# A four-layer transformer on eight cores: a stream split in two tiles, maxima added on TensorE, free choice of banks, a new order

### What does this kernel compute?

```python
def L0(x, ctx):        # pre-norm
    x = x + attn(ln(x), ln(x)) @ Wo1 + bo1        # self, 512 keys
    x = x + attn(ln(x), ctx) @ Wo2 + bo2          # cross, 77 keys
    h = ln(x) @ Wff1 + bff1                       # gated feed-forward
    lin, g = split(h); return x + (lin * g * sigmoid(1.702 * g)) @ Wff2 + bff2

def L1(src, tgt):      # post-norm; src is ctx
    x = ln(tgt + mha(tgt, tgt))                   # self, 512 keys
    x = ln(x + mha(x, src))                       # cross
    return ln(x + relu(x @ ff_w1 + ff_b1) @ ff_w2 + ff_b2)

def L2(x, ctx):
    return ln(x + attention(x, ctx))              # cross, post-norm

def L3(x, ctx):        # pre-norm; q, k, v and probabilities rounded to 8 bits
    x = x + attn8(ln(x), ln(x))          # self, 512 keys
    x = x + attn8(ln(x), ctx)                     # cross
    a, g = split(ln(x) @ ff_w1 + ff_b1); return x + (a * gelu(g)) @ ff_w2 + ff_b2
```

### What was edited?

Four things change at once. First, between layer 1's self-attention and the keys and values of layer 3, the second stream goes on as two units of 128 tokens (units 2 and 3); the first stream stays whole (unit 0). Second, in the exact self-attentions the turned maxima are accumulated on top of a product of the identity with the queries' rows, and ScalarE copies the sum (`q_shifted`) where VectorE added before. Third, the rings of banks are widened, so that a product takes whichever bank comes free first, and the two streams share the accumulation banks. Fourth, in the three exact cross-attentions both halves of the output are scaled directly out of PSUM on VectorE (`direct`), without ScalarE's copy and GpSimd's multiplication. The estimated durations and the order of all 1,289 steps are replaced (1,356 steps now).

```diff
-RINGS = {"dense": DENSE_BANKS, "first": DENSE_BANKS + SECOND_BANKS + PV_BANKS, "spread pairs": SPREAD_BANKS, "late": DENSE_BANKS + SECOND_BANKS,
-         "pairs": PAIR_BANKS, "any pairs": PAIR_BANKS + SECOND_BANKS[:1], "two pairs": SECOND_BANKS[:1] + PAIR_BANKS, "second": SECOND_BANKS, "last": LAST_BANKS, "pv0": PV_BANKS[:1], "pv1": PV_BANKS[1:]}
+RINGS = {"first": DENSE_BANKS + SECOND_BANKS + PV_BANKS, "late": SECOND_BANKS + DENSE_BANKS + PV_BANKS,
+         "pairs": PAIR_BANKS + SECOND_BANKS[:1] + PV_BANKS[1:], "last": LAST_BANKS + DENSE_BANKS + PV_BANKS[:1],
+         "pv": PV_BANKS + SECOND_BANKS + DENSE_BANKS, "pv0": PV_BANKS, "two pairs": PAIR_BANKS + SECOND_BANKS[:1] + PV_BANKS[1:]}
...
+UNITS = {"L0": (0, 1), "L1": (0, 2, 3)}
+def stream_of(unit):
+    return unit if unit < STREAMS else 1 if unit < STREAMS + TILES else 0
+def tiles_of(unit):
+    return range(TILES) if unit < STREAMS else (unit % TILES,)
+def x_units(unit):
+    return range(X_UNITS if unit < STREAMS else 1)
...
-def direct(g):
-    return g == GROUPS // PAIR - 1
+DIRECT = ("L0c", "L1c", "L2c",)
+def direct(a, g):
+    return a in DIRECT or g == GROUPS // PAIR - 1
...
-    stacked = []
-    for s in both:
-        _, y = attention_norm("L1s", s, x[s], outputs[s])
-        _, y = attention_norm("L1c", s, y, cross_attention("L1c", s, y))
-        y = feed_forward(s, "L1", y, "L1n3")
-        _, x[s] = attention_norm("L2c", s, y, cross_attention("L2c", s, y))
-        stacked += prepare("L3s", s, layer_norm(s, "L3n1", x[s]))
+    stacked, last = [], {}
+    for u in UNITS["L1"]:
+        s = stream_of(u)
+        _, y = attention_norm("L1s", u, x[s], outputs[s])
+        _, y = attention_norm("L1c", u, y, cross_attention("L1c", u, y))
+        y = feed_forward(u, "L1", y, "L1n3")
+        _, last[u] = attention_norm("L2c", u, y, cross_attention("L2c", u, y))
+        stacked += prepare("L3s", u, layer_norm(u, "L3n1", last[u]))
...
+                        added = by_scalar(*args)
+                        if added:
+                            nc.tensor.matmul(bank((kind, args)), ident_bf[:, :], spread[a, "q"][:, g, :, S * s:S * s + S],
+                                             start=True, stop=False)
                         for b in range(PAIR):
                             for u in range(TILES):
                                 i = nc.tensor.matmul(bank((kind, args))[:, S * b + 128 * u:S * b + 128 * u + 128],
                                                      max_cols[:, turn_before(args)[0], u, b, :], ident_bf[:, :],
-                                                     start=True, stop=True)
+                                                     start=not added, stop=not added or (b, u) == (PAIR - 1, TILES - 1))
...
+                    elif kind == "q_shifted":
+                        a, s, g = args
+                        act.wait_ge(*at("max_turned", args))
+                        nc.scalar.activation(spread[a, "q"][:, g, :, S * s:S * s + S],
+                                             bank(("turn_max", args)).rearrange("p (b t) -> p b t", t=S),
+                                             ACT.Copy).then_inc(*mark("q_shifted", args))
```

More of the change, by code:

```diff
@@ L135, in dense, with units_of, narrow @@
         return "first"
-    return "late" if name in LATE else "dense"
+    return "late"
+UNITS = {"L0": (0, 1), "L1": (0, 2, 3)}
[3 more added lines that the diff above has]
+    return range(TILES) if unit < STREAMS else (unit % TILES,)
+def units_of(layer, s):
+    return tuple(x for x in UNITS[layer] if stream_of(x) == s)
+def narrow(kind, args):
+    return len(args) > 1 and (late(kind, args[0]) or kind in UNIT_KINDS and args[1] >= STREAMS)
+def x_units(unit):
+    return range(X_UNITS if unit < STREAMS else 1)
+UNIT_KINDS = ("center", "square", "variance", "rstd", "normalise", "norm_out", "centred_copy", "project_n", "project", "x_add",
+              "to_q", "to_k", "to_v", "x_q", "x_score", "x_max", "x_exp", "turn_x", "x_moved", "x_probs", "times_v", "pv_bank",
+              "x_turn", "x_rows", "x_score_t", "x_times_v",
+              "out_copy", "out_sums", "out_reciprocals", "out_scale", "lin", "hidden", "integers", "values")
 PROB_SLOTS = 4
@@ L302 @@
-    "turned_cross": (1198, 1223),
-    "cross_times_v": (1211, 1212, 1243, 1244),
-    "cross_moved": (1207, 1239),
-    "store": (1268, 1288)}
+    "load": (163, 146, 0, 431, 3, 220, 338, 1025, 119),
+    "identity": (50,),
+    "center_vectors": (79,),
+    "vectors_centred": (80,),
+    "weight_mean": (490, 693, 417, 271, 233, 164, 896, 725),
+    "weight_centred": (562, 775, 486, 701, 247, 345, 1020, 968),
+    "fold_bias": (43, 48, 188, 189, 44, 49),
+    "fold_weight": (170, 579, 545),
+    "clear_x_columns": (154,),
@@ new lines @@
+    "normalise": (11, 8, 377, 416, 740, 788, 928, 959, 978, 818, 859, 947, 974, 991, 800, 863, 915, 985, 996, 1172, 1292, 1247,
+        1329),
+    "to_q": (23, 15, 293, 327, 435, 463, 686, 817, 982, 754, 886, 771, 901, 1176, 1248),
+    "to_k": (18, 12, 440, 460, 988, 997, 1000),
+    "part_hi": (24, 19, 16, 13, 455, 451, 464, 461),
+    "part_rest": (25, 20, 17, 14, 456, 454, 474, 468),
+    "part_mid": (29, 26, 28, 21, 457, 458, 475, 469),
+    "part_lo": (36, 27, 35, 22, 462, 465, 495, 477),
@@ new lines @@
+    "spread": (38, 56, 64, 73, 32, 40, 60, 74, 466, 471, 483, 492, 480, 499, 508, 510),
+    "spread_k": (39, 53, 72, 67, 33, 34, 62, 61, 470, 485, 488, 491, 481, 487, 514, 509),
+    "spread_q": (58, 57, 90, 75, 41, 42, 81, 78, 473, 472, 493, 496, 500, 501, 512, 511),
+    "to_v": (30, 31, 452, 478, 1002, 1057, 1039),
+    "values": (37, 47, 476, 479, 1004, 1058, 1040),
+    "context_k": (82, 83, 161, 162, 139, 144, 413),
+    "context_v": (46, 52, 137, 138, 45, 51, 482, 484),
+    "context_integers": (424,),
@@ new lines @@
+    "centred_copy": (291, 324, 673, 816, 746, 885, 764, 898),
+    "project": (319, 320, 375, 384, 374, 378, 411, 414, 1222, 1298, 1249, 1324),
+    "x_add": (326, 427, 379, 423, 1240, 1334, 1304, 1336),
+    "x_q": (294, 330, 687, 825, 761, 888, 772, 907),
+    "x_score": (302, 309, 331, 335, 708, 702, 835, 842, 767, 899, 781, 908),
+    "x_max": (303, 307, 311, 312, 333, 332, 342, 336, 709, 718, 704, 703, 837, 839, 843, 844, 773, 769, 906, 900, 791, 782,
+        919, 916),
+    "x_hi": (313, 343, 726, 845, 774, 910, 801, 922),
@@ new lines @@
+    "x_mid": (314, 344, 727, 854, 776, 911, 802, 923),
+    "x_turn": (323, 346, 728, 855, 784, 912, 803, 924),
+    "x_rows": (325, 348, 729, 857, 786, 917, 806, 931),
+    "x_score_t": (328, 337, 351, 355, 733, 747, 858, 903, 787, 918, 807, 932),
+    "x_exp": (329, 334, 339, 340, 352, 363, 366, 371, 736, 739, 748, 749, 874, 897, 905, 909, 789, 811, 925, 929, 812, 822,
+        937, 938),
+    "x_times_v": (341, 353, 347, 354, 364, 365, 369, 372, 755, 759, 756, 760, 913, 926, 914, 927, 832, 820, 942, 936, 813, 823,
+        956, 944),
@@ new lines @@
+    "int_out": (1139, 1232, 1279, 1314),
+    "cross_score": (1210, 1197, 1235, 1228, 1253, 1261, 1258, 1257),
+    "cross_max": (1218, 1201, 1236, 1229, 1259, 1262, 1267, 1276),
+    "cross_exp": (1221, 1206, 1254, 1237, 1260, 1263, 1274, 1277),
+    "cross_sum": (1233, 1225, 1255, 1238, 1269, 1272, 1286, 1290),
+    "cross_round": (1234, 1226, 1264, 1239, 1270, 1273, 1291, 1301),
+    "cross_probs": (1244, 1250, 1265, 1266, 1285, 1287, 1294, 1302),
+    "turn_cross": (1251, 1268, 1288, 1303),
@@ L306 @@
+    "turned_cross": (1256, 1289),
+    "cross_times_v": (1275, 1278, 1311, 1312),
+    "cross_moved": (1271, 1306),
+    "store": (1337, 1355)}
 X_LOADED, WEIGHTS_LOADED, FIRST_LOADS_ISSUED = (4.9, 5.7), (6.0, 14.3), 5.5
@@ L323, in x_head, with parent, wholes @@
 def x_head(i, b, n):
-    return PAIR * ((i + b) % PAIR) + n
+    return (PAIR * ((i + b) % PAIR) + n) % GROUP
+def parent(a, s):
+    return stream_of(s) if a in EXACT_SELF else s
+def wholes(name, s):
+    return units_of(name, s) if name in UNITS and s < STREAMS else (s,)
 class Plan:
@@ L338, in add @@
         takes = TAKES[engine].get(kind, TAKES_ELSE[engine])
-        if args and late(kind, args[0]) and kind in LATE_TAKES:
-            takes = 0.28 if (engine, kind) == ("scalar", "gate") else LATE_TAKES[kind]
+        if narrow(kind, args):
+            if kind in NARROW_TAKES:
+                takes = 0.28 if (engine, kind) in (("scalar", "gate"), ("scalar", "hidden")) else NARROW_TAKES[kind]
+            elif kind == "out_scale":
+                takes = NARROW_SCALE[engine]
         if kind in SHIFTED_TAKES and args[1:] in CROSS_SHIFTED:
             takes = SHIFTED_TAKES[kind]
+        if kind == "turn_max" and by_scalar(*args):
+            takes += COPIED_TAKES
         self.steps.append(Step(engine, kind, args, takes, [x for x in after if x], start))
@@ L409, in project @@
         for g, done in enumerate(outputs):
-            x = add("tensor", "project", a, s, g, after=[done, ends[a, s], x, weights[a + ".o"]])
```

(95 more changed lines are left out.)

299 lines of the change are left out of this document (136 added, 163 removed).

### Where does the old version spend its time?

How to read it: one execution, slowest core, us unless ns; L and a number is a source line. 1 busy time by engine, 2 the same in 40 slices (tenths; PEclk the granted TensorE clock), 3 DMA queues, 4 the chain that set the end, 5 groups by cost and what they waited for, 6 DMA issues and landing times.

```text
span 318.1 us, 7792 instructions; the slowest of 8 cores (314.9 to 318.1 us)
## 1 busy us (share of the span) xinstructions
PE 290.0 (91%) x2862; PEld 184.6 (58%) x2862; DVE 232.8 (73%) x505; ACT 221.6 (70%) x414; POOL 69.3 (22%) x117
## 2 busy tenths in 40 slices
PE   8998999999899998899999999998999788989786
PEld 8765333436557665434334556565658666768675
DVE  3699999965538689889987463452537899997854
ACT  2758678868288676558686945645474399988795
POOL 8021001200036200000400000200000178673630
PEclk9999999999999999699999999999999999999999
DMA  6990000000000000000000000000000000000000
GB/s 116 248 302 20 2 1 2 2 0 2 2 2 2 3 0 2 0 2 2 0 3 2 2 0 2 3 0 0 2 2 1 2 0 0 5 0 2 3 0 20
DMA packets 3396, 6.04 MB, mean 19 GB/s; under 512 B 800, under 2 KB 2080, under 8 KB 3360
## 3 DMA queue, kind: packets, MB, share of 16 engines
q1 hardware_dynamic: 3360, 5.54, 6.4%
HBM read 5.41 MB, written 0.13 MB: 17 GB/s over the span
## 4 chain that ended last, share of the span: by engine, by line
PE 54%; DVE 31%; ACT 7%; issue 6%; POOL 0%; DVEq 0%; ACTq 0%; POOLq 0%
DVE neg_max L1837 10%; PE banks L1406 7%; PE banks L1160 6%; DVE neg_max L1929 4%; PE banks L1271 4%; PE banks L1329 4%; PE banks L1356 4%; PE banks L1288 4%; PE banks L1297 3%; PE banks L1192 3%; PE banks L1183 3%; PE banks L1393 3%; PE banks L1238 3%; DVE L0s_terms L1851 3%; PE banks L1202 2%
## 5 line engine op out<-in xcount | busy, mean ns | idle before, releaser
L1562 ACT ACTIVATE probs<-banks 128x1024 f32<-128x1024 f32 x64 | 63.7, 1023 | 24.9 <-PE banks L1393 24.5
L1837 DVE TENSOR_REDUCE neg_max<-banks 128x2 f32<-128x1024 f32 x64 | 76.0, 1219 | 4.0 <-PE banks L1356 3.2
L1160 PE MATMUL banks<-mean_weights 128*128 128x128 f32 x332 | 55.4, 299 | 1.7 <-POOL complement L1060 1.2
L1160 PEld LDWEIGHTS banks<-mean_weights 128*128 128x128 f32 x332 | 47.0, 203 | 10.9 <-issue 5.8
L1113 POOL TENSOR_TENSOR hidden<-hidden,out_sums 128x256 f32<-128x256 f32 x10 | 7.3, 730 | 157.8 <-ACT out_sums L1577 157.8
L1406 PE MATMUL banks<-probs,v_ones 128*32 128x256 f32 x512 | 38.9, 396 | 0.1
L1606 ACT ACTIVATE probs<-banks,neg_max_scaled,quant_scalars 128x512 f32<-128x512 f32 x32 | 24.8, 792 | 7.0 <-POOL neg_max_scaled L1128 6.9
L1553 ACT ACTIVATE probs<-banks 77x1024 f32<-77x1024 f32 x24 | 23.4, 1014 | 2.7 <-PE banks L1276 2.6
L1726 DVE TENSOR_REDUCE neg_max<-banks 128x8 f32<-128x616 f32 x24 | 18.1, 794 | 7.8 <-PE banks L1238 7.8
L1135 POOL TENSOR_SCALAR probs<-probs,prob_reciprocals 128x512 f32<-128x512 f32 x32 | 21.9, 693 | 4.2 <-DVE prob_reciprocals L1937 3.7
L1406 PEld LDWEIGHTS banks<-probs,v_ones 128*32 128x32 f32 x512 | 11.8, 110 | 13.9 <-issue 10.5
(11 more groups left out here) (179 smaller groups left out, 556.1 us busy)
## 6 DMA issues: line engine op xcount, KB each, us to landing
weights<-weights_in SPq DMA_DIRECT2D x3, 512.0 KB, 11.2
weights<-weights_in SPq DMA_DIRECT2D x3, 256.0 KB, 11.0
weights<-weights_in SPq DMA_DIRECT2D x1, 704.0 KB, 8.4
weights<-weights_in SPq DMA_DIRECT2D x1, 448.0 KB, 10.9
weights<-weights_in SPq DMA_DIRECT2D x2, 192.0 KB, 7.4
term_rows<-term_rows_in SPq DMA_DIRECT2D x4, 96.0 KB, 4.6
weights<-weights_in SPq DMA_DIRECT2D x1, 320.0 KB, 10.6
x<-x_t SPq DMA_DIRECT2D x2, 128.0 KB, 2.7
```

The lines of the kernel that those rows point to most:

```text
L1160: nc.tensor.matmul(banks[:, place, 0:128], mean_w[:, :], mean_w[:, :], start=True, stop=True)
L1562: nc.scalar.activation(P[:, p.place["probs", args], :].rearrange("p (e q) -> p e q", e=PAIR), banks[:, place:place + PAIR, :], ACT.Exp, sc ...
L1837: nc.vector.tensor_reduce(nmax[:, ATTENTIONS.index(a), s, u, h:h + PAIR], banks[:, place:place + PAIR, :], AX.X, ALU.max, negate=True).the ...
```

### How fast was the old version?

| what | value |
|---|---|
| time, median of 3 | 320.33 us (320.09 to 320.89) |
| the profiled execution's own time | 319.96 us |
| its span (slowest core, core 2) | 318.1 us |
| spans of the eight cores | 314.9 to 318.1 us |
| granted TensorE clock | 0.989 on cores 1 to 3, 1.000 on the others |
| TensorE busy | 290.0 us, 91%, of which 55.4 us filler products of line 1160 |
| VectorE busy | 232.8 us, 73% |
| ScalarE busy | 221.6 us, 70% |
| GpSimd busy | 69.3 us, 22% |

### Did it help?

The edit saved 4.7% of the run time.

The changed kernel took 304.93 us (median of 4 runs, 304.51 to 306.89) against 320.4 us: a ratio of 0.9528 (95% interval 0.9485 to 0.9571), 15.5 us less. The profiled execution took 304.51 us, its longest span is 302.7 us (core 5).

The account below looks back on a forecast made before the run. VectorE was taken to bound both exact self-attentions, and waits for one another's results the layer 1 and 2 chains. Gains of 5.5 + 4 - 0.5 = 9 us gave 311.3 us, range 304.5 to 317.5.

Parts of the forecast that it names:

- 5.5 us for the additions: Both exact self-attentions: taking eight additions of 684 ns each off VectorE, the bounding engine, saves 5.5 us in all.
- only bank choice and order change: Last stage, layer 3: nothing but bank choice and order changes there, and 0.5 us is lost again.
- 2.5 to 3 us were forecast for each self-attention: Per exact self-attention: about 4.1 us of additions leave VectorE, but other waits then end the chain, leaving 2.5 to 3.
- 4 us were forecast for the chains: Layers 1 and 2: a third independent chain and direct scaling recover 4 of an estimated 16 us of TensorE filler and idling.
- 0.15 us forecast per split step: Split second stream, layers 1 and 2: fixed costs paid twice, about 0.15 us per split step on ScalarE and VectorE.
- the direct scaling as part of the gain: Cross-attentions lose the copy, GpSimd's slow multiplication and its hand-over; counted with the split in the 4 us.
- The way to a slower time: Layers 1 and 2: doubled small operations, no gaps, late operands; stage grows 8 us, giving 322.5 us; slower has chance 0.07.

Follow-up runs that it names:

- the run with three more loads: Changed kernel with the cross-attentions' outputs copied by ScalarE and scaled on GpSimd again, first order, logarithm and exponential between sigmoid gates: 312.28 us, ratio 0.9751.
- the run with the gates together: Changed kernel with the outputs copied and scaled on GpSimd again, in an order without logarithm or exponential between a stream's sigmoid gates: 307.69 us, ratio 0.9600.
- the kernel with the copied outputs: Changed kernel with cross-attention outputs copied by ScalarE and scaled on GpSimd again, here in the order keeping each stream's sigmoid gates together: 307.69 us.

### Why the time fell below the forecast, and what made it fall

The main cause is the free choice of PSUM banks. The kernel before with only the new rings and an order planned for them took 309.15 us; with the old rings and an order searched in the same way it took 318.77. That is 9.6 of the 15.5 us. The split of the second stream comes next: with all other parts in and the second stream whole, the kernel took 310.21 us, 5.3 more than the changed kernel's 304.93. The new order alone gave 1.6 us, from fewer dips of the clock (the median core kept its 315.8 against 315.9 us); the maxima on TensorE and the direct scaling, added to the free banks, gave nothing (309.15 to 310.21). On the median core the ladder reads 315.9 before, 315.8 with a new order, 306.5 with the free banks, 306.1 with the maxima on TensorE and the outputs scaled directly as well, 301.6 with the split.

**Right: the direction.** Faster was forecast with a chance of 0.88, and the time lies within the range of 304.5 to 317.5 us, at its lower edge. The 311.3 us forecast as likeliest were 6.4 too many. That the range held, by 0.4 us, was in good part luck: the largest term of the sum, 5.5 us for the additions, measured 1.4, and the largest part of the gain had no term at all.

**Wrong: the sum had no term for the banks.** The prediction read the chains as dependent steps that wait for one another's results, and took the new rings for a detail ("only bank choice and order change" stood there for a loss of 0.5 us). With the new rings alone 9.6 us went. A product that was ready waited for its bank, or for its place in an order that had to respect so few banks. The code said so: the accumulations of a stream had one bank of their own, so the second half of a cross-attention's output couldn't be accumulated before the first half had been copied out. With the old rings and a new order the trace has this wait: the copy of the first half starts at 95.05 us and takes 0.39, and the weight loads of the second half start at 95.56, released by it; with the new rings all 32 products run in one go (1.93 us) and the copy follows. This wait is 0.6 us at most, and most of the 9.6 us shows only indirectly: as filler products, 54.1 us in all on core 5 before, and as an order that could be packed more tightly. How the 9.6 us divide among the rings is open. The Trainium skill, in "PSUM — Partial Sum Buffer", Specifications, counts 8 banks of 2 KiB per partition. Scores take two neighbouring ones at a time here. The kernel before gave the scores for the maxima a choice of two such pairs and the transposed scores a choice of three; the changed kernel gives both four.

**Wrong: what the additions on VectorE are worth.** The forecast was 5.5 us, from VectorE being busy for 93 to 96% of both self-attentions. With the maxima put back on VectorE alone the kernel took 306.31 us, 1.4 more. In layer 1's self-attention VectorE then had 3.6 us more to do and the stage was 1.9 us longer, where 2.5 to 3 us were forecast for each self-attention. Without the split even that was gone, if cores with the same granted clock of 0.97 in the self-attention are compared: it and the chains of layers 1 and 2 together took 124.6 us with the free banks alone (54.3 + 70.3) and 125.7 to 125.9 us with the maxima moved and the outputs direct as well (52.6 + 73.3 on one of three such cores). The self-attention was 1.7 us shorter, and the chains took 3.0 us more. A busy share near the whole says which engine fills a stage, not that the stages behind it can take what is saved.

**Right in its mechanism, wrong in its size: the split.** 4 us were forecast for the chains from the split and the direct scaling. The split alone is worth 6.1 us there on cores at full clock, 73.3 to 67.2, and 5.3 in the time, a part of which is fewer dips. Its fixed costs on ScalarE were larger than the 0.15 us forecast per split step: a half costs 364 ns where the whole costs 474, so 0.25 us more for two. They were hidden all the same, since ScalarE is busy for only 43.1 of the stage's 67.3 us. These are the two forms of one activation in the changed kernel, core 5:

```profile
L1604 ACT ACTIVATE rest<-banks,eps 128x256 f32<-128x256 f32 x11 | 5.2, 474 | 3.7 <-PE banks L1283 3.6
L1604 ACT ACTIVATE rest<-banks,eps 128x128 f32<-128x128 f32 x14 | 5.1, 364 | 5.1 <-PE banks L1283 5.1
```

**Wrong: the direct scaling as part of the gain.** With the copies and GpSimd's multiplication back, in an order that keeps the sigmoid gates together, the median core took 301.5 us against 301.6. That the time was 307.69 us comes from single cores whose granted clock fell to 0.967, in every run of that kernel; whether the copies or the order bring these dips is open.

**Too small: the loss in layer 3.** 0.5 us were forecast, 1.7 measured on core 5 (67.1 to 68.8). The rings aren't the cause: with them alone five cores took 65.4 or 65.5 us there, at a clock of 0.97, less than the 67.2 before. A part is the clock. In that same kernel the three cores at 0.92 took 67.1 or 67.2 us, 1.7 more for 0.05 of the mean clock, and the changed kernel has 0.90 to 0.95 there on all eight cores, where the kernel before has 1.00. Another part comes with the split: at a clock of 0.95 layer 3 took 66.1 us without it and 68.7 or 68.8 with it. But the border between the chains and layer 3 lies where the first chain is done, so some of this is work moved across it. A term for the clock was missing from the forecast.

The way to a slower time, that a third chain finds no gaps, did not come: in the chains TensorE's filler time fell from 17.85 to 10.71 us on core 5.

### What carries over to other kernels?

Where engines wait in a fixed order and products draw their banks from small rings, count the banks as an engine: widen the rings before work is moved between engines. Time taken off a busy engine is worth what the next stage can take up, so look at the two stages together, and split a chain where the engines behind it are half idle. Compare stages on cores with the same granted clock: one dip on the core that is looked at changed a difference from 6.1 to 7.6 us here. When parts are undone for a test, each needs an order of its own, and that order has to be looked at in the trace before its time is believed.

### What did the runs show of the hardware?

A change of ScalarE's table in the middle of a group cost 1.3 us each time: the activation before the load ended at 96.81 us, the load took 1.28 us from 96.83, and the next activation started at 98.12. The Trainium skill, in "ScalarE: Activation LUTs", What ACT_TABLE_LOAD costs, states 1283 ns for the load, which the trace has, and a drain of about 1380 ns more for each switch, which it has not; the measurement decides. Its advice to group functions by table set (same page, Rules for kernel authors) is borne out by the run with three more loads, whose median core was 8.0 us slower than that of the run with the gates together (309.5 against 301.5), though the two orders differ in more than that.

Dips of the granted clock cost single cores up to 5 us: in one execution of the kernel with the copied outputs, cores at 0.977 to 0.989 had spans of 300.5 to 301.4 us and cores at 0.966 and 0.967 of 305.5 to 305.9. The pages of two cores of that execution, core 0 first and then core 5, show the same dips late and one early dip that only core 0 has:

```profile
PEclk9997799999999999999999999999999697999979
...
PEclk9999999999999999999999999999999598999989
```

Core 0's granted clock is 0.82 from 26 to 28 us and 0.50 from there to 34 us, that is 1.2 instead of 2.4 GHz; from 24 to 28 us its TensorE had been busy for 2.87 of 4 us. Core 5 was busy for 3.30 us of the same stretch and stayed at 1.00. Core 0 reaches the end of layer 0's self-attention at 70.9 us, core 5 at 67.3.

The kernel before loses less to it: its clock is 1.000 on most cores and 0.989 on the others, with spans of about 315.5 and 318.5 us. In its profiled execution the difference is one dip in the self-attention of layer 1, which took 56.6 or 56.7 us at a clock of 0.94 and 54.5 us at 1.00.
